# A kernel of seven-product matrix multiplies on eight cores: layer norm shared anew between engines, and both projections added into the output in DRAM

### What is the reference?

```python
xn = _layernorm(x, axis=-1)                      # x: (1, 8192, 2048) float32
# branch 1
xz = einsum('bsh,ih->bsi', xn, W_in)             # W_in (8192, 2048)
x1, z = split(xz, 2, axis=-1)
x1 = einsum('bsk,ik->bsi', x1, conv_w)           # conv_w (4096, 4096)
a = einsum('bsi,hi->bsh', (x1 * D) * silu(z), W_out)
# branch 2
h = relu(einsum('bpd,hd->bph', xn, W1) + b1)
h = relu(einsum('bpd,hd->bph', h, W2) + b2)
f = einsum('bpd,od->bpo', h, W3) + b3
return x + a + f                                 # (1, 8192, 2048) float32
```

### Which lines change?

Layer norm: GpSimd normalizes tile 3 and ScalarE tiles 2, 4, 5 and 6, where VectorE had 3, 5 and 6; VectorE keeps 0, 1 and 7, the last in two halves. Transposes use eight PSUM banks by a fixed table where they had four in turn, copies are dealt out and ordered anew, and the product (0, 2) comes behind the first half of tile 7's transposes. Projections: X is copied to OUT in DRAM by eight transfers issued from ScalarE in pairs 3, 7, ..., 31; the XB and PS tensors, GpSimd's additions and the residual loads go away. Each closed tile is stored by GpSimd's queue with an addition into OUT, from a ring of seven; for WO the tiles of products 3 and 4 are copied from PSUM by ScalarE; b3 is loaded per chunk of W3 and added on VectorE. The last two tiles load their part of OUT ahead of time, are closed with one VectorE addition behind the last product, and are stored plainly on SyncE's queue.

```diff
+NRING = 7
...
 TM = [
-    dict(w="WO", src="GS", res="XB", dst="PS"),
-    dict(w="W3", src="H2S", res="PS", dst="OUT"),
+    dict(w="WO", src="GS"),
+    dict(w="W3", src="H2S"),
...
-    for name in ("XB", "PS"):
-        dram[name] = nc.dram_tensor(name, [TC, HID], F32, kind="Internal")
...
-            return sM[:, 2048 + i * 512:2048 + (i + 1) * 512]
+            return sM[:, 1024 + i * 512:1024 + (i + 1) * 512]
...
-        EVB = [4, 5, 6, 7]
+        TRB = {(0, 0): 0, (0, 1): 1, (1, 0): 2, (1, 1): 3, (2, 0): 4, (2, 1): 5, (3, 0): 6, (3, 1): 7,
+               (4, 1): 0, (5, 1): 1, (7, 1): 2, (4, 0): 3, (6, 1): 4, (5, 0): 5, (6, 0): 6, (7, 0): 7}
...
+        def norm_halves(j):
+
+            sbase = j * 32
+            for q in (1, 0):
+                dve.need(tk_rstd[j], tk_x[j], tk_tr[j - 4])
+                tk_norm[j] = dve.do(lambda e, q=q: e.tensor_scalar(
+                    xtm(j)[:, q * 1024:(q + 1) * 1024], xt(j)[:, q * 1024:(q + 1) * 1024],
+                    sST[:, sbase + 24:sbase + 25], sST[:, sbase + 27:sbase + 28],
+                    ALU.subtract, ALU.mult), c_dve)
+                tk_half[(j, q)] = tk_norm[j]
...
-        def transposes(j):
-
-            pe.need(tk_norm[j], tk_id)
-            for q in ((0, 1) if j < 4 else (1, 0)):
-                b = EVB[ev_n[0] % 4]
+        def transposes(j, qs=None):
+
+            pe.need(tk_id)
+            for q in qs or ((0, 1) if j < 4 else (1, 0)):
+                pe.need(tk_half.get((j, q), tk_norm[j]))
+                b = TRB[(j, q)]
                 pe.need(bank_tok.get(b))
                 view = ps[b][:].bitcast(BF16)
                 for kk in range(8):
...
         S(3)
+        E(1, 0)
         R(3)
-        E(1, 0)
+        norm(3, pool, c_pool)
         E(1, 1)
+        E(2, 0)
         S(4)
         negmean_dve(4)
-        N(3)
-        transposes(3)
         R(4)
         N_act(4)
+        transposes(4)
         S(5)
-        E(2, 0)
-        E(2, 1)
-        transposes(4)
+        negmean_dve(5)
         R(5)
-        E(3, 0)
-        E(3, 1)
+        N_act(5)
         S(6)
-        N(5)
+        negmean_dve(6)
+        R(6)
+        N_act(6)
+        E(2, 1, dve)
+        transposes(3)
         transposes(5)
-        R(6)
+        S(7)
+        E(3, 0, dve)
+        R(7)
         E(4, 1)
-        E(4, 0)
-        S(7)
-        N(6)
         E(5, 1)
-        R(7)
-        E(5, 0, dve)
+        norm_halves(7)
+        w_sum(0, 2)
         transposes(6)
-        w_sum(0, 2)
-        for si in range(3):
-            form[(si, 2)], form_tok[(si, 2)] = xn["11"], [tk_evac["11"][-1]]
-        product((0, 2), 0, 2, 1, 0, [])
-        N(7)
-        transposes(7)
         E(6, 1)
+        transposes(7, (1,))
         E(7, 1)
         gran[8] = gran[9] = tk_norm[6]
         gran[10] = gran[11] = tk_norm[7]
         load_ready(-1, 5)
         w_sum(0, 5)
         w_sum(1, 2)
-        E(6, 0, dve)
         w_sum(1, 5)
-        for si in range(3):
-            form[(si, 5)], form_tok[(si, 5)] = xn["22"], [tk_evac["22"][-1]]
-        E(7, 0, dve)
         for t in range(4):
             tile_form(1, t)
         w_sum(0, 1)
-        product((0, 5), 0, 5, 0, 0, [])
+        E(3, 1)
+        E(4, 0)
+        E(5, 0)
+        for si in range(3):
+            form[(si, 2)], form_tok[(si, 2)] = xn["11"], [evac_of[(3, 0)]]
+            form[(si, 5)], form_tok[(si, 5)] = xn["22"], [tk_evac["22"][-1]]
+        product((0, 2), 0, 2, 1, 0, [bank_tok[1], *tk_evac["11"]])
+        transposes(7, (0,))
+        E(6, 0, dve)
+        E(7, 0, dve)
+        product((0, 5), 0, 5, 0, 0, [bank_tok[0]])
         product((1, 2), 0, 2, 4, 1, [bank_tok[4]])
-        product((1, 5), 0, 5, 3, 1, [])
+        product((1, 5), 0, 5, 3, 1, [bank_tok[3]])
+        pe.need(*[bank_tok[x] for x in (2, 5, 6, 7)])
         for t in range(4):
             tile_form(3, t)
...
-        def xb_load(j):
-            i = j % 2
-            if j == 0:
-                pool.need(*[tk_norm[x] for x in range(NT)])
-                t = pool.do(lambda e: e.dma_start(f_f32(5, 0), dram["BB3"][:]), c_b3, 16)
-                tk_bs["b3"] = t
-            if j >= 2:
-                pool.need(tk_bs[j - 2])
-            tk_bs[("l", j)] = pool.do(lambda e: e.dma_start(f_f32(4, i), dram["X"][j * 128:(j + 1) * 128, :]),
-                                      c_bx[i], 16)
-
-        def xb_add(j):
-            i = j % 2
-            pool.need(tk_bs["b3"], tk_bs[("l", j)])
-            t = pool.do(lambda e: e.tensor_tensor(f_f32(4, i), f_f32(4, i), f_f32(5, 0), ALU.add), c_pool)
-            pool.need(t)
-            tk_bs[j] = pool.do(lambda e: e.dma_start(dram["XB"][j * 128:(j + 1) * 128, :], f_f32(4, i)),
-                               c_bs[i], 16)
+        tk_xc = {}
+
+        def x_copy(j):
+            rows = slice(j * 128, (j + 1) * 128)
+            tk_xc[j] = act.do(lambda e: e.dma_start(dram["OUT"][rows, :], dram["X"][rows, :]), c_bx[j % 2], 16)
...
-                bg = [tk_bs[6], tk_bs[7], tk_ba.get(7)]
+                bg = [tk_norm[j] for j in range(6)]
...
-            if g < 16 and g % 2 == 1:
-                xb_load(g // 2)
-            if 1 < g <= 16 and g % 2 == 0:
-                xb_add(g // 2 - 1)
+            if g % 4 == 3 and g < 4 * NT:
+                x_copy(g // 4)
...
-        def r_load(n):
+        def is_end(n):
+            return len(items) - 2 <= n < len(items)
+
+        tk_res = {}
+
+        def res_load(n):
+
             si, c, m, u = items[n]
-            i = n % 6
-            if n < 6:
-                pool.need(*[tk_store[x] for x in (L, L - 1, L - 2)])
-            else:
-                pool.need(tk_rst[n - 6])
-            if si == 1:
-                pool.need(tk_rst[n - 32])
+            sp.need(tk_rst[n - 32], tk_rst[n - NRING])
+            src = place("OUT", si, c, m, u)
+            tk_res[n] = sp.do(lambda e: e.dma_start(by_tiles(ring(n % NRING)), src), c_res[u], 16)
+
+        def r_store(n):
+
+            si, c, m, u = items[n]
+            i = n % NRING
+            if is_end(n):
+                sp.need(tk_ro[n])
+                dst = place("OUT", si, c, m, u)
+                tk_rst[n] = sp.do(lambda e: e.dma_start(dst, by_tiles(ring(i))), c_end[u], 16)
+                return
+            pool.need(tk_ro[n], tk_rst.get(n - 32))
             if n == 0:
-                pool.need(tk_bs[6], tk_bs[7])
-            src = place(TM[si]["res"], si, c, m, u)
-            tk_rl[n] = pool.do(lambda e: e.dma_start(ring(i).rearrange("p (b i) -> p b i", b=2), src), c_rl[i], 16)
-
-        def r_store(n):
-            si, c, m, u = items[n]
-            i = n % 6
-            pool.need(tk_ro[n])
-            dst = place(TM[si]["dst"], si, c, m, u)
-            tk_rst[n] = pool.do(lambda e: e.dma_start(dst, ring(i).rearrange("p (b i) -> p b i", b=2)), c_rs[i], 16)
+                pool.need(tk_xc[6], tk_xc[7])
+            dst = place("OUT", si, c, m, u)
+            tk_rst[n] = pool.do(lambda e: e.dma_start(dst, ring(i).rearrange("p (b i) -> p b i", b=2),
+                                                      accum_op=ALU.add), c_rs[i], 16)
...
+        def ring_free(line, n):
+
+            if n < NRING:
+                line.need(*e_start, *[tk_store[x] for x in (L, L - 1, L - 2)])
+            else:
+                line.need(tk_rst[n - NRING])
...
+        def b3_load(c):
+
+            sp.need(*(b3_used[-1:] or [*e_start, *[tk_store[x] for x in (L, L - 1, L - 2)]]))
+            c0 = 1024 + NRING * 512
+            src = dram["BB3"][:, :].rearrange("p (h n i) -> p h n i", h=2, n=NCH)[:, :, c, :]
+            tk_b3[c] = sp.do(lambda e: e.dma_start(sM[:, c0:c0 + 2 * CW].rearrange("p (h i) -> p h i", h=2), src),
+                             c_b3, 16)
...
         def o_close(n):
             si, c, m, u = items[n]
-            r = ring(n % 6)
+            r = ring(n % NRING)
             bank = ps[OB["A" if m in (3, 6) else "B"][u]][:]
+            tok = tk_pe[("o", si, c, m, u)]
+            half = {3: 0, 4: 1, 6: 1, 7: 0}[m]
+            if m in (3, 4) and si == 0:
+                act.need(tok)
+                ring_free(act, n)
+                tk_ro[n] = act.do(lambda e: e.activation(r, bank, AF.Copy, bias=0.0, scale=1.0), c_act)
+                return
             if m in (3, 4):
-                dve.need(tk_pe[("o", si, c, m, u)], tk_rl[n])
-                tk_ro[n] = dve.do(lambda e: e.tensor_tensor(r, bank, r, ALU.add), c_dve)
+                dve.need(tok, tk_b3[c])
+                ring_free(dve, n)
+                tk_ro[n] = dve.do(lambda e: e.tensor_tensor(by_tiles(r), by_tiles(bank), b3_at(half), ALU.add), c_dve)
                 return
-            out = fbuf(u) if m == 6 else e_buf(u)
-            dve.need(tk_pe[("o", si, c, m, u)], ot[("e", u)], ot.get(("f", u)) if m == 6 else None)
-            if n < 8:
-                dve.need(*e_start)
-            t = dve.do(lambda e: e.tensor_tensor(out, bank, e_buf(u), ALU.add), c_dve)
```

(134 more changed lines are left out.)

### Where does the old version spend its time?

One profiled execution on the slowest core, in us unless ns is written; L12 is line 12 of the kernel. 1 busy time (PEld: TensorE's weight loads), 2 busy tenths in 40 slices (PEclk: granted clock), 3 DMA queues, 4 the chain that ended last, 5 costly groups with the idle time before them and its releaser, 6 DMA issues.

```text
span 1808.6 us, 24736 instructions; the slowest of 8 cores (1797.7 to 1808.6 us)
## 1 busy us (share of the span) xinstructions
PE 1760.8 (97%) x9911; PEld 977.2 (54%) x9984; DVE 900.4 (50%) x1137; ACT 229.1 (13%) x355; POOL 212.6 (12%) x265
## 2 busy tenths in 40 slices
PE   3999999999999999999999999999999999999998
PEld 2444444444444444444444444444445788888887
DVE  7744444444444674444444743333333654466443
ACT  4111122222222200000000011111111000000000
POOL 0123220000000000000000000000000122212221
PEclk8999999999999999999999999999999999999999
DMA  9566653333347534333345733223337755885532
GB/s 290 179 231 210 229 182 136 140 134 112 139 146 263 172 118 140 127 113 118 132 140 183 259 117 107 91 97 113 117 117 244 224 191 176 268 261 187 166 115 71
DMA packets 58015, 296.33 MB, mean 164 GB/s; under 512 B 7600, under 2 KB 7600, under 8 KB 40368
## 3 DMA queue, kind: packets, MB, share of 16 engines
q1 hardware_dynamic: 29376, 167.79, 28.9%
q0 software_dynamic: 28240, 126.89, 19.7%
q10 hardware_dynamic: 288, 0.08, 0.0%
HBM read 227.62 MB, written 67.11 MB: 163 GB/s over the span
## 4 chain that ended last, share of the span: by engine, by line
PE 90%; DVE 4%; DMA 3%; issue 1%; POOL 0%; ACT 0%; DVEq 0%; SPq 0%; POOLq 0%; ACTq 0%
PE ps L293 72%; PE ps L867 18%; DVE sF L240 2%; DMA sM<-XB 1%; DVE sST L313 1%; DVE sW L240 1%; DMA PS<-sM 1%; DMA H2S<-sM 1%; DMA sF<-X 1%; POOL sM L898 0%; PE ps L377 0%; DVE sM L335 0%; DVE sM L584 0%; DVE sM L562 0%; DVE sM L929 0%
## 5 line engine op out<-in xcount | busy, mean ns | idle before, releaser
L293 PE MATMUL ps<-sF,sW 128*128 128x512 bf16 (+1 forms) x6199 | 1352.7, 379 | 5.7 <-ACT sF L398 0.8
L293 PEld LDWEIGHTS ps<-sF,sW 128*128 128x128 f16 x6272 | 613.6, 98 | 743.4 <-issue 6.2
L240 DVE TENSOR_TENSOR sW<-sW 128x1024 f16<-128x1024 f16 (+1 forms) x480 | 442.6, 954 | 174.5 <-DMA sW<-W 129.8
L867 PE MATMUL ps<-sW,sF 128*128 128x256 f16 x3584 | 394.5, 273 | 6.3 <-DVE sM L929 3.0
L867 PEld LDWEIGHTS ps<-sW,sF 128*128 128x128 bf16 x3584 | 351.0, 98 | 49.9 <-issue 8.3
L557 DVE TENSOR_TENSOR sM<-ps,sM 128x512 f32<-128x512 f32 x80 | 55.4, 692 | 321.1 <-ACT sM L552 321.1
L613 DVE TENSOR_TENSOR sM<-ps,sM 128x512 f32<-128x512 f32 (+1 forms) x160 | 110.2, 690 | 118.8 <-PE ps L293 118.6
L552 ACT ACTIVATE sM<-ps 128x512 f32<-128x512 f32 x80 | 47.8, 598 | 602.6 <-PE ps L293 579.0
L240 DVE TENSOR_TENSOR sF<-sF 128x2048 bf16<-128x2048 bf16 (+2 forms) x94 | 104.3, 1176 | 0.5 <-DMA sF<-H1S 0.5
L594 ACT ACTIVATE sM<-sM,sCN 128x512 bf16<-128x512 f32 x64 | 46.2, 724 | 243.0 <-DVE sM L613 242.9
L562 DVE TENSOR_TENSOR sM<-ps,sM 128x512 f32<-128x512 f32 x80 | 55.0, 688 | 22.9 <-PE ps L293 22.9
(11 more groups left out here) (38 smaller groups left out, 316.4 us busy)
## 6 DMA issues: line engine op xcount, KB each, us to landing
sW<-W SPq DMA_DIRECT2D x48, 1024.0 KB, 8.3
sW<-WC SPq DMA_DIRECT2D x32, 1024.0 KB, 8.1
sW<-WX SPq DMA_DIRECT2D x32, 512.0 KB, 6.4
sW<-WZ SPq DMA_DIRECT2D x32, 512.0 KB, 4.7
sW<-W SPq DMA_DIRECT2D x32, 512.0 KB, 4.5
sW<-WO SPq DMA_DIRECT2D x16, 1024.0 KB, 8.2
X1S<-sM POOLq DMA_DIRECT2D x16, 512.0 KB, 6.3
sF<-X POOLq DMA_DIRECT2D x8, 1024.0 KB, 8.8
```

Of the source, the lines that this page charges most:

```text
L240: return line.do(lambda e: e.tensor_tensor(out, a, b, ALU.subtract if sub else ALU.add), c)
L293: return e.matmul(ps[bank][:], sW[:, c0 + k * 128:c0 + (k + 1) * 128], rhs[:, k * TH:(k + 1) * TH], start=st0, stop=last, skip_group_check ...
L867: return e.matmul(ps[bank][:, lo:lo + CW], lhs[:, k * TH + tp * 128:k * TH + (tp + 1) * 128], w[:, k * CW:(k + 1) * CW], start=start, stop ...
```

### How long did it take before?

| | |
|---|---|
| time, median of 3 runs | 1805.95 us (1804.3 to 1806.08) |
| time of the profiled execution | 1810.24 us |
| its span on the slowest core (core 4) | 1808.6 us; the other cores 1797.7 to 1804.9 us |
| TensorE busy | 1760.8 us (97%) |
| VectorE busy | 900.4 us (50%) |
| ScalarE busy | 229.1 us (13%) |
| GpSimd busy | 212.6 us (12%) |
| GpSimd add of 128x2048 f32 (L532), 8 times | 4583 ns each |
| chain that ended last | TensorE 90%, VectorE 4%, DMA 3%, issue 1% |

### Faster or slower?

Run time went down by 0.63%.

The changed kernel takes 1794.92 us where the kernel before takes 1805.95 us; the ratio is 0.9937, with a 95% interval of 0.9918 to 0.9957. The median is of four executions; ratios leave out those in which the cores of a die ran at a lower granted clock, here one of 2117.65 us. The page of the changed kernel shows TensorE with the same work (1760.9 us against 1760.8 us) in a span 15.6 us shorter, and the chain of work that ended last is 97% TensorE, where it was 90%.

What follows compares the result with a forecast made beforehand. TensorE, busy 97% of the span with unchanged products, was the bound, so only its waits at the start, in the projections and behind the last product could shrink: 4 + 4.5 + 2.5 = 11 us, giving 1795 us, 8 times in 10 between 1788 and 1802.

Steps and rivals of the forecast that it cites:

- The start: Before the projections: VectorE sets the pace, three normalizations leave it, and the steady products come about 4 us earlier.
- the other thing that the forecast named: At the start: tile 7's transposes no longer stand behind a product; no size of its own within the 4 us.
- GpSimd's pass: At the start: GpSimd has time for tile 3 if it needs no more than the 4.6 us of its larger addition.
- The projections: TensorE's waits of near 6 us for late residuals and sums; without residual loads VectorE isn't held, gain 4.5 us.
- The end: Behind the last product: one addition of 0.69 us leaves and the last store goes by another queue, gain 2.5 us.
- The strongest other side: Adding stores hold the ring of seven; eight chunks keep TensorE waiting some 2 us each, 16 us, 1811 us; slower: 0.07.

Runs made afterwards that it cites:

- new start alone: The kernel before with the new layer norm, banks and order of the first stage, nothing else changed; ratio to the kernel before 0.9991 (0.998 to 1.0001).
- old start and no loads: The changed kernel with the old layer-norm sharing, four banks in turn and old first-stage order; 1800.0 us median, ratio to the kernel before 0.9954 (0.9938 to 0.997).

### Why was the prediction right?

The main cause of the 11.0 us: TensorE does the same products, and three stretches in which it waited or had ended are shorter. Over the eight cores the projections begin 3.9 us earlier, lose 2.4 us less, and 4.45 us less follow the last product: 10.7 us in the mean span, from 1802.15 to 1791.43 us. The prediction was 1795 us, from terms of 4, 4.5 and 2.5 us; the time is 1794.92 us. All three stretches were named rightly. That the sum came out to 0.1 us is luck: in the mean over the cores two of its terms are off by some 2 us each, one up and one down.

**The start, 4 us forecast, 3.9 measured: right in size, with half of its reason.** The forecast let VectorE set the pace, put tile 7's statistics at 33 us instead of 34.74 and the first sums 5.3 us earlier. Counted from each core's first statistics they came 1.1 us (25.00 against 26.05) and 4.5 us earlier. VectorE does pace them: with tile 3 normalized by VectorE again, both came 1.46 us later, and the projections began 0.6 to 1.1 us later. But early sums alone gain nothing. The gain needs the other thing that the forecast named, that tile 7's transposes no longer stand behind a product: with the product alone put back ahead of them, and the layer norm still shared anew, the sums came as early and the projections began 4.4 us later. ScalarE sat idle for 3.86 us on the core read and its row of copies came late. The size itself has a spread: with the old start the projections began at 1393.04 and 1393.36 us in two executions, with the new one between 1389.50 and 1390.05 us in four, so the gain is 3.0 to 3.9 us.

**GpSimd's pass was allowed 4.6 us, by its larger addition; it took 7.23 us.** That step was wrong and cost little: the pass ran beside the statistics of three tiles, and the transposes behind it waited 0.25 us.

**The projections, 4.5 us forecast, 2.4 measured in the mean over the cores: the mechanism was right, the size was read from one core.** Without residual loads TensorE waits no longer for VectorE's closings. The forecast took the waits of one core in one execution, near 6 us, and expected to win back 4.5 us of them. That core lost 9.2 us of 407.54 (behind the waits it also ran for 4 us at a granted clock of 0.50 to 0.73 of full speed, and the 1664 products there took 183.74 us, where two other cores needed 182.08 us); three others lost 2.4 to 4.4 us, and the last four under 0.4 us, each against the 398.32 us of the shortest. One reading was not exact: the tile for which TensorE waited 2.50 us had no late residual of its own; VectorE came late to it, behind sums, after standing 2.64 and 1.55 us for the residuals of two earlier tiles. That the loads were the cause is shown from four sides. VectorE stood 9.7 to 14.4 us for them on the four cores that lost 2.4 us and more, and 5.2 to 7.5 us on the others. With the new start alone, and the loads kept, seven of eight cores waited. With the old start and no loads the projections took 398.3 us on six cores and 399.65 at most. And when VectorE closed the tiles that ScalarE closes in the changed kernel, no core waited.

**The end, 2.5 us forecast, 4.45 measured: the term that was mis-sized.** One addition of 0.69 us with its wait of 0.17 us gives 0.86 us. The other queue gives 2.0 us: with the two last stores on GpSimd's queue again 5.44 us followed the last product, and 3.45 on SyncE's. The Trainium skill, DMA: Bandwidth & Descriptors, section SWDGE vs HWDGE vs iDMA, says that the hardware path sets a transfer up faster than the software path of GpSimd; the trace agrees, with 0.39 us of issue against 0.73. But about half of the 2.0 us is a term that the forecast had nothing for: where GpSimd waits for the last store, the instruction that ends its program, which the trace calls DRAIN, comes behind that store. It was 1.05 us long in that run, and in the changed kernel it runs beside the last products. The rest, about 1.6 us, is again mostly this DRAIN, which took 2.52 us in the kernel before. The store itself was hardly slower, with 2.5 us from issue to landing before and 2.2 us after. Why the DRAIN was longer before stays open.

**The strongest other side, stores that add into DRAM and hold the ring, didn't happen.** Each of the 62 issues takes GpSimd 1.2 us instead of 0.7 us, and they land in 5.3 us in the median; TensorE has no wait for a closed tile in the projections on any core of the changed kernel.

The three terms add up core by core and not in the time. The new start alone, in the kernel before, made the mean span 3.4 us shorter and the time only a ratio of 0.9991 (0.998 to 1.0001), since the slowest core is then one with large residual waits. In the changed kernel, with those waits gone, taking the new start away made the mean span 3.6 us longer and moved the ratio from 0.9937 to 0.9954, within the intervals. By that second ratio the other two terms are worth 8.3 us in the time, and with 4.45 us for the end about 4 us is left for the projections, an estimate whose interval reaches from 1 to 7 us. In the time, the forecast's 4.5 us may thus have been nearer than in the mean, since the slowest core before is the one that lost most.

### What carries over to other kernels?

Where the time is that of the slowest of several cores, read every core's timeline before sizing a wait: a wait on some cores can swallow a gain that all of them have, and the page of the slowest core shows it larger than its mean. In a pipeline at the start of a kernel, look for a long operation ahead of a short one that feeds other engines: putting it back cost 4.4 us here, and putting one pass back on VectorE 0.6 to 1.1 us. What follows the last product is paid in full on every core: one addition less, the last store on another queue, and with it GpSimd's last instruction off the path, were the largest term in the mean over the cores.

### What did the runs show of the hardware that was not expected?

GpSimd took 7.23 us for a pass of one 128x2048 input with two scalars per partition, f32 to bf16, beside VectorE's statistics, and 4.58 us for an addition of two such f32 inputs in the kernel before; VectorE takes 1.34 us for the same pass. The Trainium skill, GPSIMD Engine Reference, section 4.1 Engine selection, calls operations of one input roughly line-rate there; this pass doesn't agree.

A store with addition costs GpSimd 1.2 us to issue and a plain one 0.7 us, for the same 256 KB.

GpSimd's last instruction, DRAIN, took 2.52 us on all eight cores of the kernel before, 1.05 us with two plain stores behind 62 that add, and 0.89 us in the changed kernel. Where GpSimd waits for the last store, this follows it; where SyncE does, with a DRAIN of 0.01 us, it doesn't.

Waits of 0.70, 0.36 and 2.02 us within 11 us were followed on one core by a granted clock of 0.50 of the full 2.4 GHz from 1619 to 1621 us, with TensorE busy throughout, and by 183.74 us for the next 1664 products. On two other cores, which waited 2.01 and 1.93 us at the same place and not just before, the same 1664 products took 182.08 us.
